# Typed rows of a graph kernel: evacuated by ScalarE and biased by GpSimd instead of VectorE, with two small loads issued earlier

**Trace summary.** One profiled execution on the slowest core, in us unless ns is written; L12 is line 12 of the kernel. 1 busy time (PEld: TensorE's weight loads), 2 busy tenths in 40 slices (PEclk: granted clock), 3 DMA queues, 4 the chain that ended last, 5 costly groups with the idle time before them and its releaser, 6 DMA issues. The chain is left out here.

```text
span 9988.4 us, 77595 instructions
## 1 busy us (share of the span) xinstructions
PE 4676.3 (47%) x16496; PEld 3465.7 (35%) x16496; DVE 5746.0 (58%) x19149; ACT 741.0 (7%) x1970; POOL 6583.0 (66%) x6544
## 2 busy tenths in 40 slices
PE   0563034545444454444565654777663333433333
PEld 0453023333333333333333333555442323432223
DVE  8675047777455555555587877777773333433334
ACT  0000000000000000000133332111120000000000
POOL 5777766665666656666577774677646666556665
PEclk9765567777777776777776666555555565665555
DMA  2343011112211121111211112222212111121112
GB/s 42 80 100 76 1 39 45 46 46 40 56 46 46 46 52 46 46 47 47 49 47 47 47 47 55 68 71 72 69 49 64 46 46 47 42 63 47 47 47 53
DMA packets 405854, 517.26 MB, mean 52 GB/s; under 512 B 137378, under 2 KB 304102, under 8 KB 405126
## 3 DMA queue, kind: packets, MB, share of 16 engines
q0 software_dynamic: 208736, 381.82, 16.4%
q1 hardware_dynamic: 193626, 129.06, 4.4%
q10 hardware_dynamic: 3020, 1.36, 0.1%
HBM read 476.00 MB, written 38.09 MB: 51 GB/s over the span
## 5 line engine op out<-in xcount | busy, mean ns | idle before, releaser
L1837 POOL DMA_INDIRECT RING<-TAB,IDX x2418 | 2310.1, 955 | 1246.8 <-issue 698.0
L1317 PE MATMUL PS<-RB,RING 128*128 128x256 f32 x4836 | 1656.8, 505 | 1852.2 <-DVE RB L671 1076.5
L1317 PEld LDWEIGHTS PS<-RB,RING 128*128 128x128 f32 x4836 | 1170.7, 253 | 2338.1 <-DVE RB L671 1231.4
L685 DVE TENSOR_TENSOR RB<-RB,PS 128x128 f32 x2490 | 715.8, 287 | 1545.2 <-remote 1262.2
L685 DVE TENSOR_TENSOR RA<-RA,PS 128x256 f32 x2418 | 993.7, 411 | 1047.6 <-remote 895.1
L1317 PE MATMUL PS<-OH,RING 128*128 128x128 f32 x3324 | 767.1, 405 | 1154.0 <-DVE OH L674 644.8
L671 DVE TENSOR_SCALAR RB<-IOTA,KEY,WE 128x256 f32<-128x256 f32 x2418 | 1068.1, 442 | 402.1 <-remote 234.4
L1786 POOL DMA_INDIRECT REC<-RC x800 | 959.8, 1200 | 300.8 <-issue 242.6
L1851 POOL DMA_INDIRECT RING<-TABQ,IDX x806 | 892.0, 1107 | 346.9 <-issue 237.1
L1837 POOL DMA_INDIRECT RING<-TABN,IDX x830 | 784.0, 945 | 502.9 <-issue 235.0
L1317 PEld LDWEIGHTS PS<-OH,RING 128*128 128x128 f32 x3324 | 666.5, 298 | 1250.2 <-DVE OH L674 682.8
(11 more groups left out here) (380 smaller groups left out, 6141.9 us busy)
## 6 DMA issues: line engine op xcount, KB each, us to landing
RING<-in_edge_attr_dram SPq DMA_DIRECT2D x830, 64.0 KB
RING<-TAB,IDX POOLq DMA_INDIRECT x2418
RA<-KRD SPq DMA_DIRECT2D x52, 512.0 KB
RING<-TABN,IDX POOLq DMA_INDIRECT x830
RING<-TABM,IDX POOLq DMA_INDIRECT x830
RING<-TABQ,IDX POOLq DMA_INDIRECT x806
REC<-RC POOLq DMA_INDIRECT x800
TAB<-HN SPq DMA_DIRECT2D x18, 512.0 KB, 3.2
```

The lines of the kernel that those rows point to most:

```text
L685: v.tensor_tensor(sl, sl, sums_of(k, weighted), ALU.add).then_inc(s_ad, 1)
L1317: m = t_.matmul(sums_of(t, wide), GD[:, slot_, :], one_hot(t, wide), start=True, stop=True)
L1837: p.indirect_dma_start(GD[:, t % SLOTS, :], None, table, bass.IndirectOffsetOnAxis(ap=idx[:, t:t + 1], axis=0)).then_inc(s_ring[t // 4 % 1 ...
```

**Timings so far.**

| what | us |
|---|---|
| median of 3 runs | 9976.99 (9975.61 to 9985.39) |
| the profiled execution, its own time | 9990.16 |
| its span | 9988.4 |
| VectorE's last sum of the mean pass ends | about 8705.2 |
| last biased typed row (VectorE) ends | 8769.96 |
| first typed gather (GpSimd) starts | 8776.36 |
| busy in the whole span: GpSimd, VectorE, TensorE, ScalarE | 6583, 5746, 4676, 741 |

**Task.**

```python
# third layer: mean over incoming edges
out = segment_sum(x_nei[src] + edge_attr @ w_edge_W.T, dst, n)
h3 = relu(x @ w_self_W.T + w_self_b + out / deg)
...
# fourth layer: the message depends on the type of the edge (0 or 1)
m_data = X[src] @ W_data.T + b_data
m_ctrl = X[src] @ W_control.T + b_control
msg = where(edge_types == 0, m_data, m_ctrl)
out = relu(segment_sum(msg, dst, n) + (X @ W_self.T + b_self))
```

**Patch.** VectorE no longer evacuates the typed rows. ScalarE copies them from PSUM to the staging half, between a group's normed rows and its turned copies. GpSimd adds the bias rows in place, one instruction for each group, before SyncE stores the half. The loads of the index columns and of the bias column of the own term are issued during the mean pass. Two semaphores that no engine waits for are no longer made.

```diff
-            for g in range(9):
+            for g in range(8):
                 if g < 7:
                     pre3_rows(g)
                     stats(3, g)
-                if 1 <= g < 8:
+                if g:
                     factors(3, g - 1)
-                if g >= 2:
-                    typed_rows(g - 2)
...
-                    v.tensor_tensor(STAGE[g % 2][:, k - k0:k - k0 + n, :],
-                                    PS[(k // 2) % 4][:, 0:256 * n].rearrange("p (a b) -> p a b", b=256),
-                                    BROW.unsqueeze(1).to_broadcast([128, n, 256]), ALU.add).then_inc(s_t3, 1)
...
-            for g in range(8):
+            def typed_rows(g):
+                k0, k1 = span8(g)
+                for k in range(k0, k1, 2):
+                    n = min(2, k1 - k)
+                    a_.wait_ge(s_t3_t, min(k + 2, NT))
+                    if k == k0 and g >= 2:
+                        a_.wait_ge(s_tabm[g % 2], 16 * (g // 2))
+                    a_.activation(STAGE[g % 2][:, k - k0:k - k0 + n, :],
+                                  PS[(k // 2) % 4][:, 0:256 * n].rearrange("p (a b) -> p a b", b=256), ACT.Copy).then_inc(s_t3, 1)
+
+            for g in range(9):
                 if g < 7:
                     root(3, g)
-                if g:
+                if 1 <= g < 8:
                     normed(3, g - 1)
+                if g >= 2:
+                    typed_rows(g - 2)
+                if 1 <= g < 8:
                     turned(3, g - 1, HT)
...
             gathers(MEAN, TAB2, IDX1)
+            p.wait_ge(s_brow, 32)
+            for g in range(7):
+                k0, k1 = span8(g)
+                st = STAGE[g % 2][:, 0:k1 - k0, :]
+                p.wait_ge(s_t3, (k1 + 1) // 2)
+                p.tensor_tensor(st, st, BROW.unsqueeze(1).to_broadcast([128, k1 - k0, 256]), ALU.add).then_inc(s_t3b, 1)
...
             s_.dma_start(ATC, ATTD).then_inc(s_attl, 16)
+            s_.dma_start(IDX0[:, :], I3D).then_inc(s_i3l, 16)
+            s_.dma_start(COLS[:, 15:16], b_self.rearrange("(p k) -> p k", k=1)).then_inc(s_bs, 16)
...
             for g in range(7):
                 k0, k1 = span8(g)
-                s_.wait_ge(s_t3, (k1 + 1) // 2)
+                s_.wait_ge(s_t3b, g + 1)
                 s_.dma_start(T3v[:, k0:k1, :], STAGE[g % 2][:, 0:k1 - k0, :]).then_inc(s_tabm[g % 2], 16)
-            s_.wait_ge(s_n3.sem, s_n3.n)
-            s_.dma_start(COLS[:, 15:16], b_self.rearrange("(p k) -> p k", k=1)).then_inc(s_bs, 16)
-            s_.dma_start(IDX0[:, :], I3D).then_inc(s_i3l, 16)
```

More of the change, by code:

```diff
@@ L185, in program @@
         s_krow = [sem(f"key_rows{i}") for i in range(2)]
-        s_nr = [sem(f"normed{i}") for i in range(4)]
+        s_nr = [sem(f"normed{i}") if i in ACT_NORMS else None for i in range(4)]
         post = Count(sem("post_v"))
@@ L189, in program @@
         s_attl, s_own_t, own = sem("att_load"), sem("own_t"), Count(sem("own_v"))
-        s_n3_t, s_n3, s_t3_t, s_t3 = sem("nei_t"), Count(sem("nei_v")), sem("tab3_t"), sem("tab3_a")
+        s_n3_t, s_n3, s_t3_t, s_t3, s_t3b = (sem("nei_t"), Count(sem("nei_v")), sem("tab3_t"), sem("tab3_a"),
+                                              sem("tab3_p"))
         s_brow, s_bs, s_i3l, s_self_t, s_self = sem("b_rows"), sem("b_self"), sem("i3_load"), sem("self_t"), sem("self_a")
@@ L1221, in pre3_rows @@
                 v.wait_ge(s_n3.sem, s_n3.n)
[L1223 to L1230, removed]
-                    v.tensor_tensor(STAGE[g % 2][:, k - k0:k - k0 + n, :],
-                                    PS[(k // 2) % 4][:, 0:256 * n].rearrange("p (a b) -> p a b", b=256),
-                                    BROW.unsqueeze(1).to_broadcast([128, n, 256]), ALU.add).then_inc(s_t3, 1)
             own_done(own)
-            v.wait_ge(s_brow, 32)
-            for g in range(9):
+            for g in range(8):
                 if g < 7:
```

**Estimate beforehand.** GpSimd's first typed gather sets the end: last ScalarE copy near 8774, a 5 us add, last store near 8777, plus 4.7 us gives 8781 to 8782 against 8776.36. So +5 us on 9977: 9982 us, range 9969 to 9998.

**After the run.** The edit hardly moved the run time (+0.14%).

| | before | changed |
|---|---|---|
| median of 40 runs each, side by side | 9989.09 us | 10003.24 us |
| range | 9972.79 to 10002.64 | 9985.53 to 10020.58 |
| ratio | | 1.0014, 95% interval 1.0009 to 1.0019 |
| profiled execution, its own time / span | 9990.16 / 9988.4 us | 9997.8 / 9995.9 us |

The change costs 14.15 us, 0.14%: inside the 0.2% band, but clear of the noise and more than forecast.

What follows compares the result with a forecast made beforehand.

Steps and rivals of the forecast that it cites:

- the overlap of GpSimd's adds with VectorE: Between the gather passes: GpSimd's add was counted as 5 us for the last full group, after ScalarE's last copy.
- ScalarE's copies against VectorE's shed work: Loop before the typed gathers: four copies of 0.69 us per group against 2.48 us shed by VectorE, about cancelling.
- The index load: Before the first typed gather: last in the queue, it would no longer follow the last table store, about 2 us.
- the first gather carries the end one for one: Typed gather pass: 830 gathers of 945 ns with 475 us of waits follow, so moving the first moves the end.
- The way to the slower side: GpSimd's add takes 15 us per group, six full groups queue for 90 us, end near 10,020 us; slower: chance 0.08.

**Why the prediction missed.**

The main cause of the 14.15 us is GpSimd's bias add of 2048 elements a partition, in two ways. **It stops VectorE (8.2 us of the stage), and it stands in front of the stores (4.3 us).** With everything of the change in place and the add shrunk to one column, the kernel took 9987.2 us beside 9984.0 us for the one before, no difference beyond the noise of about 10 us, and the stage (from VectorE's first neighbour sum to GpSimd's first typed gather) was 72.9 us instead of 87.2; with the old kernel untouched and the same adds made beside it for nobody, it took 10001.3 us beside 9984.0 us.

The 17.4 us that the stage grew by in the traces split so:

- **3.1 us: what stayed with the small add.** These are ScalarE's copies in the loop, the handshakes and the early loads together; no run takes them apart. The copies of the last full group ended 4.9 us later than before (67.4 against 62.5 us from the first neighbour sum), and the way from there to the gather was 1.8 us shorter (5.5 against 7.3 us). On this way two stretches of TensorE were 2.7 us longer: the typed products of the third and fifth group took 6.30 and 6.77 us, at a mean granted clock of 0.58 and 0.54, against 5.40 and 4.97 us, at 0.68 and 0.73, before (1.0 is 2.4 GHz, the lower level of 0.5 is 1.2 GHz). Ahead of the third group's, TensorE had been idle for 3.5 of 4.8 us, before for 1.6 of 2.9. This did not come with the add: with the full one they took 6.25 and 6.42 us. It does not always come with ScalarE's copies either: another run that has them showed 5.64 and 5.41 us. What sets it stays open.
- **8.2 us: up to the copies of the last full group** (75.6 against 67.4 us). In this stretch three VectorE instructions took 4.34, 3.67 and 4.34 us under adds instead of 0.28, 0.17 and 0.28. Against the small add, ScalarE's rows of the third group were 4.6 us later, behind the first stop, and those of the fifth 8.6 us, behind the third stop as well. The second made the fourth group's rows later, but the chain of waits of the changed kernel does not run through it: it goes from the first stop over TensorE's third typed products to the third stop. The two stops on the chain are 8.6 us; TensorE's fifth typed products, 0.35 us shorter, make that 8.2. With the add shrunk and full adds made beside it for nobody, the same sum comes out: instructions of 4.50 and 2.17 us on the chain (3.7 and 2.0 us late) and 2.0 us less of typed products leave 3.7 us, and 3.7 us were measured.

  From the changed kernel's chain of waits, 8720 to 8760 us; the first row is the stretch of the first stop:

```profile
8724.40 4.08 issue
...
8739.13 6.25 PE PS L1537 x16
...
8749.22 4.25 DVE XS L1219
```

- **6.1 us: behind those copies** (11.6 us to the first gather against 5.5). 4.3 of it is the add in front of the last full store (issued 4.6 us after the copies instead of 0.3). The other 1.8 us is the way from that store to the gather, 7.0 against 5.2 us; why it is longer stays open. It was 7.3 us in the kernel before, 6.8 us with the early loads alone and 5.2 us in all three runs with small or cut adds.

Point by point:

- **The step that failed** is the overlap of GpSimd's adds with VectorE. The sum counted the add once, as 5 us of GpSimd's own time behind the last copy, and put its effect on the loop at nothing, without a reason. Its length was right (4.5 us measured), but adds held VectorE for 4.34, 3.67 and 4.34 us, the first and the last of these on the chain. The sum had the first gather 75 us after the first neighbour sum and it came at 87.2 us; 8.2 of these 12 us were lost in the loop under the adds.
- **ScalarE's copies against VectorE's shed work** were said to about cancel, with ScalarE's last copy at 8774 us, 67.5 us after the first neighbour sum. That held without the full add: 68.7 us with the small one, but 80.2 us in the changed kernel. Four copies were priced at 2.8 us and took 2.0 us back to back; the loop was late by 1.6 us at the fifth group's rows all the same.
- **The index load** was credited with 2 us. Moved alone, it gave 0.45 us between the last typed row and the first gather, because a table store then released the gather almost as late. From that store to the gather the prediction took 4.7 us; it was 6.1 us (8780.05 to 8786.19).
- **That the first gather carries the end one for one** was right: 1212.0 and 1209.7 us from there to the end, and the two stage differences that are clear of the noise (+17.4 for the change, +16.1 for the adds beside the old kernel) lie near those of the medians (+14.15, +17.2).
- **The way to the slower side** was an add three times as long, 15 us. It was not that; an add of the expected length did it.
- **The size:** +5 us was forecast, +14.15 measured, inside the 0.2% band and just outside the range. The range was also set round a median of three runs, 9977, where 40 runs gave 9989: the runs spread over 30 us, and three of them put the base 12 us too low.

**What to carry to other kernels.**

Before work is moved to GpSimd "because it is idle", look at what VectorE does meanwhile: if it has instructions with two SBUF inputs, or `tensor_scalar` from SBUF to SBUF, a long GpSimd add that reads SBUF stops the next of them until it ends (4.34 us instead of 0.28 here), even when nobody waits for the result. Such a stop shows in the trace as a busy VectorE instruction far over its usual time that ends with GpSimd's. If the work has to go there, cut it into short instructions (5.3 us of stage came back, in one trace; the gain in the kernel's time was not measured), or, not tried here, let VectorE read one input from PSUM. And a move that unloads the engine of the loop can lose its gain if its result passes through an instruction in front of the store that gates the next pass: here that was 4.3 us.

**What the runs showed of the hardware.**

- GpSimd's f32 add of two SBUF inputs takes 4.51 us for 2048 elements a partition, and eight adds of 256 take 5.50 to 5.96 us. The Trainium skill, "GPSIMD Engine Reference", section "3.1 Elementwise — side-by-side cycle accounting", gives 4497 ns for the first; the traces agree.
- Size is no shelter: a VectorE instruction on a single element a partition took 3.33 us (usually 0.16) when it came 1.2 us after an add had started.
- VectorE with one input in PSUM and one in SBUF never waited: the 18 neighbour sums that started under a large or cut add, over four kernels, took at most 0.35 us, as the others do.
- Between back-to-back GpSimd adds of 256 elements VectorE got its turn each time: its two-input sums took 0.55 us instead of 0.28, at most 0.81 us, so the two alternate.
